# Pairwise bilinear layer: two more tiles in the ring of x, loaded inside tile 0, and a helper matrix placed in a working buffer

**Trace summary.** How to read it: one execution, slowest core, us unless ns; L and a number is a source line. 1 busy time by engine, 2 the same in 40 slices (tenths; PEclk the granted TensorE clock), 3 DMA queues, 4 the chain that set the end, 5 groups by cost and what they waited for, 6 DMA issues and landing times.

```text
span 249.4 us, 3909 instructions
## 1 busy us (share of the span) xinstructions
PE 212.5 (85%) x1300; PEld 170.4 (68%) x1324; DVE 168.3 (68%) x329; ACT 144.1 (58%) x238; POOL 184.6 (74%) x164
## 2 busy tenths in 40 slices
PE   7698799989898989999999999898989899997000
PEld 2476577868686868787777778686868687875000
DVE  5877976767685877767686767676858777688000
ACT  4678784766666576665665747666665766533000
POOL 7002999798997979797979797989979797768000
PEclk9679999999999999999999999999999999999755
DMA  6898597999999799999999999999999999999991
GB/s 221 263 355 347 227 342 322 410 367 413 416 412 412 319 413 392 424 426 412 416 444 409 441 412 434 420 423 417 426 408 415 424 438 421 430 426 428 425 392 73
DMA packets 15192, 96.12 MB, mean 385 GB/s; under 512 B 2117, under 2 KB 3141, under 8 KB 11589
## 3 DMA queue, kind: packets, MB, share of 16 engines
q1 hardware_dynamic: 14901, 95.57, 93.9%
q10 hardware_dynamic: 272, 0.31, 0.4%
HBM read 10.61 MB, written 85.20 MB: 384 GB/s over the span
## 4 chain that ended last, share of the span: by engine, by line
PE 52%; POOL 19%; issue 9%; ACT 7%; DMA 3%; DVE 2%; POOLq 1%; SPq 1%
PE slot L520 23%; PE slot L512 17%; POOL out_sb L273 12%; PE turned L504 10%; POOL x_parts L263 7%; ACT t_sb L345 6%; DMA b_sb<-in_L_rec_b_dram 2%; PE slot L550 2%; DMA bias_rows<-b_parts 1%; DVE out_sb L433 1%; POOLq L124 1%; SPq L214 1%; DVE x_parts L413 0%; ACT W_stack L317 0%; DVE x_stack L423 0%
## 5 line engine op out<-in xcount | busy, mean ns | idle before, releaser
L433 DVE TENSOR_TENSOR out_sb<-slot,x_sb 128x544 f32<-128x544 f32 (+18 forms) x306 | 153.2, 554 | 58.8 <-PE slot L520 55.7
L273 POOL TENSOR_TENSOR out_sb<-t_sb,x_sb 128x768 f32<-128x768 f32 (+3 forms) x94 | 120.0, 1300 | 31.8 <-ACT t_sb L345 29.3
L520 PE MATMUL slot<-W_stack,x_stack 128*128 128x512 f32 (+15 forms) x560 | 141.0, 362 | 0.0
L504 PE MATMUL turned<-ident_r,x_parts 128*128 128x128 f32 x400 | 102.4, 329 | 12.6 <-POOL x_parts L263 5.8
L512 PE MATMUL slot<-bias_rows,ones 128*128 128x512 bf16 (+1 forms) x312 | 105.3, 384 | 2.7 <-DMA bias_rows<-b_parts 1.2
L520 PEld LDWEIGHTS slot<-W_stack,x_stack 128*128 128x128 f32 x560 | 97.9, 193 | 12.0
L337 ACT ACTIVATE x_stack<-turned 128x512 fp32r<-128x512 f32 (+1 forms) x112 | 60.0, 551 | 53.4 <-PE turned L504 53.2
L504 PEld LDWEIGHTS turned<-ident_r,x_parts 128*128 128x128 f32 x400 | 75.3, 196 | 20.9 <-ACT x_stack L337 17.3
L263 POOL TENSOR_TENSOR x_parts<-x_sb,x_parts 128x448 fp32r<-128x448 f32 (+2 forms) x60 | 62.5, 1054 | 13.4 <-ACT x_parts L329 13.4
L345 ACT ACTIVATE t_sb<-slot 128x1024 f32<-128x1024 f32 x47 | 48.2, 1026 | 24.1 <-PE slot L520 22.2
L512 PEld LDWEIGHTS slot<-bias_rows,ones 128*128 128x128 bf16 x336 | 31.1, 97 | 20.9 <-issue 1.6
(11 more groups left out here) (19 smaller groups left out, 10.9 us busy)
## 6 DMA issues: line engine op xcount, KB each, us to landing
out_dram<-out_sb SPq DMA_DIRECT2D x12, 2816.0 KB, 13.7
out_dram<-out_sb SPq DMA_DIRECT2D x13, 1504.0 KB, 13.1
out_dram<-out_sb SPq DMA_DIRECT2D x13, 880.0 KB, 15.4
x_sb<-in_r_x_dram SPq DMA_DIRECT2D x16, 416.0 KB, 10.3
out_dram<-out_sb SPq DMA_DIRECT2D x3, 1280.0 KB, 6.8
out_dram<-out_sb SPq DMA_DIRECT2D x3, 720.0 KB, 5.8
out_sb<-in_L_rec_W_dram SPq DMA_DIRECT2D x4, 512.0 KB, 6.0
out_dram<-out_sb SPq DMA_DIRECT2D x3, 576.0 KB, 6.6
```

Of the source, the lines that this page charges most:

```text
L273: last = nc.gpsimd.tensor_tensor(out_sb[t % 2][:, a:a + w], t_sb[n % 2][:, at:at + w], x_sb[t % RING][:, i + 1:F, :].rearrange("p f d -> p ...
L433: last = nc.vector.tensor_tensor(out_sb[t % 2][:, a:a + w], slot[use_of(t, u) % SLOTS][:, at:at + w], x_sb[t % RING][:, i + 1:F, :].rearra ...
L504: done = nc.tensor.matmul(turned[j % T_BANKS][:, at:at + P], x_parts[t % 2][:, i, :, :].rearrange("p r d -> p (r d)"), ident_r[:, :], star ...
L520: done = nc.tensor.matmul(slot[use_of(t, u) % SLOTS][:, a:z], x_stack[t % 2][:, place[i] * P:(place[i] + 1) * P], W_stack[:, unit_at[u] + ...
```

**Timings so far.**

| | before |
|---|---|
| median of 3 runs | 250.15 us |
| profiled execution | 251.32 us |
| span of its trace | 249.4 us |
| PE busy | 212.5 us (85%) |
| DVE / ACT / POOL busy | 168.3 / 144.1 / 184.6 us |
| DMA packets | 96.12 MB, mean 385 GB/s |
| HBM read / written | 10.61 MB / 85.20 MB |
| load of x, issue to landing | median 10.3 us (x16, 416.0 KB each) |

**Computes.**

```python
# x: (2048, 26, 32) fp32, W: (325, 32, 32), b: (325, 32)
I, J = np.triu_indices(26, k=1)                        # 325 pairs i < j
t = einsum('bpd,ped->bpe', x[:, I, :], W) + b[None]    # (2048, 325, 32)
out = t * x[:, J, :]
```

**Modification.** The ring of x has six tiles in place of four. The first four are loaded as before; tiles 4 and 5 are loaded behind the seventh store of tile 0. The load behind the stores of tile t is then that of tile t + 6. `pick` gives up its buffer and becomes a view of the last six blocks of 128 columns of `x_stack[0]`.

```diff
-    SLOTS, T_BANKS, RING = 3, 2, 4
+    SLOTS, T_BANKS, RING = 3, 2, 6
+
+    AHEAD, AFTER = 4, 7
...
-        pick = sb("pick", [P, PARTS, 6, D], fp32r)
...
+        pick = x_stack[0][:, (F - 7) * P:].rearrange("p (c q d) -> p c q d", c=PARTS, q=6)
...
-            load_x(sp, 2)
-            load_x(sp, 3)
+            for t in range(2, AHEAD):
+                load_x(sp, t)
             for t in range(TILES):
-                for u, lo, hi in stores_of(t):
+                for n, (u, lo, hi) in enumerate(stores_of(t)):
+                    if t == 0 and n == AFTER:
+                        for k in range(AHEAD, RING):
+                            load_x(sp, k)
                     a, z = first_col(lo), first_col(hi)
```

**Estimate beforehand.** The DMA queues were taken to bound the kernel at its end; moving two loads (0.85 MB) into earlier idle time should take the whole 2.05 us off the end, other terms adding nothing, giving 248.1 us, range 247.3 to 249.3 us.

**Outcome.** The edit saved 0.78% of the run time.

The changed kernel takes 248.25 us (median of 4 runs, 248.21 to 248.54) against 250.15 us (median of 4 runs, 250.01 to 250.94). The ratio is 0.9922, with a 95% interval of 0.9896 to 0.9947: faster by 1.9 us.

What follows compares the result with a forecast made beforehand.

Steps and rivals of the forecast that it cites:

- The sum: From 84 us on the DMA engines have 0.85 MB less to move, and the whole 2.05 us should reach the end.
- The bytes fit into idle time ahead of tile 4: Behind tile 0's seventh store, 24 to 28 us has 2.4 us idle for 2.05 us of loads; 80 to 84 us keeps 1.5.
- The queue does not run dry at the last tile: Older stores queued when the last tile's stores start shrink from 3.4 to about 1.4 us of work, not to nothing.
- Matrix and ring cost nothing by their place: The matrix moved into the stack's free end adds no wait or instruction; the compute loop keeps its pace.
- the way to the other side: Loads delay tile 0's stores or late weights work; steady loop starts about 1 us later, 250.9 us; slower has chance 0.04.

**Why the prediction was right, and what it had not seen.**

**The main cause, shown.** The changed kernel is 1.9 us faster because two loads of x were moved from the stretch in which the DMA queue is always full to the stretch ahead of it, in which the queue had idle time. The kernel is bound by its DMA queue from the last moment at which the queue is nearly empty (share 0.08 in the microsecond from 83 us before the change), just ahead of tile 4's first store, to the end. Each load that stands behind this moment costs its transfer time, and the loads moved ahead of it cost nothing. Below, the rest is the span less the start of tile 4's first store, over one trace of each kernel, and the bytes are what the DMA engines moved in it:

| kernel | loads of x behind tile 4's first store | span, start of that store | rest | bytes in it |
|---|---|---|---|---|
| before | 8 | 249.4, 83.27 | 166.1 us | 67.5 MB |
| six tiles in the ring, loads in the old order | 8 | 247.1, 81.07 | 166.0 us | 67.5 MB |
| two loads moved, but to just behind tile 4 | 8 | 249.2, 82.42 | 166.8 us | 67.5 MB |
| one load moved into tile 0 | 7 | 248.7, 83.61 | 165.1 us | 67.1 MB |
| changed kernel: two moved into tile 0 | 6 | 246.6, 82.43 | 164.2 us | 66.7 MB |
| two loads moved to behind tile 0 | 6 | 247.8, 83.75 | 164.1 us | 66.6 MB |

A load fewer is about 1.0 us and 0.4 MB less. A load is 0.426 MB, and the changed kernel's queue moved 421 GB/s from 84 to 228 us, which makes 1.01 us. The third row is 0.7 us off its two neighbours at equal bytes. In its last 4 us the engines were busy for only 0.06 or 0.07, about the share of one engine of 16; why that end took longer isn't known.

**The sum: two loads are worth 2.05 us.** Right: the medians fell by 1.9 us, from 250.15 to 248.25, against a forecast of 248.1. With one load moved the ratio to the kernel before was 0.9960 (0.9931 to 0.9989), or 1.0 us (0.3 to 1.7). That the number came out so near is partly luck: the prediction took the start of tile 4's first store as fixed, and by the estimate from their spans both median runs had it at 82.1 us, while over the six traces it varied by 2.7 us.

**The bytes fit into idle time ahead of tile 4.** Right. The DMA share of 24 to 28 us rose from 0.39 to 0.91, and that of 80 to 84 us stayed (0.62, 0.63), as did that of the 4 us ahead of tile 4's first store (0.82, 0.81). The kernel with its two loads just behind tile 4's stores, which reached tile 4 at the same moment as the changed kernel (82.42 and 82.43 us), has 0.47 in 24 to 28 us. The idle stretch inside tile 0 is not needed for it: with both loads behind all stores of tile 0 the kernel also gained (ratio 0.9942, 0.9911 to 0.9973). What is needed is to be ahead of the last idle stretch, which ends at tile 4's first store: with the two loads just behind tile 4's stores the ratio was 1.0001 (0.9973 to 1.0029).

**The queue does not run dry at the last tile.** Right, and the size was near: 1.4 us of older stores were forecast to be left in it when the last tile's stores start. In the changed kernel the engines moved 0.451 x 4 + 0.416 x 8 + 0.129 x 4 + 0.010 x 5 = 5.70 MB from 228 us on. GpSimd's pair of products ended at 224.66 + 2.54 = 227.20 us, 0.80 us earlier, which at 421 GB/s is 0.34 MB more. Of these 6.04 MB the last tile's 5.32 MB are taken off: 0.72 MB, or 1.7 us.

**Matrix and ring cost nothing by their place.** Right within what was measured: with the loads put back into the old order and both kept, the ratio was 0.9986 (0.9958 to 1.0015), and with both kept and two loads just behind tile 4 it was 1.0001 (0.9973 to 1.0029). An effect of under 0.3% is not excluded.

**The loads would delay the start of the steady loop (the way to the other side).** It did not happen. The two loads are issued at 21.59 us. From the product that VectorE starts just ahead of that (at 20.29 us before, at 19.43 us after) to tile 4's first store it is 62.98 us before and 63.00 us after, so they delayed nothing that the loop waits for.

**What the prediction had not seen.** It took the compute loop's start as fixed. It isn't, and because the queue restarts at tile 4's first store, a slower front (what runs ahead of that store) makes the whole execution slower by the same time. Between the two traces it was 0.84 us, and a reader who compares only them would give the change 2.8 us. By the rows, most of it is one pair of instructions in tile 0. In the kernel before, VectorE's row for `x_parts` and the one behind it, and GpSimd's row (start, us):

```profile
19.10 1.26 DVE L413 TENSOR_TENSOR x_parts<-x_sb,x_parts 128x384 fp32r<-128x384 f32 x1
20.29 1.27 DVE L433 TENSOR_TENSOR out_sb<-slot,x_sb 128x608 f32<-128x608 f32 x2
```

```profile
19.07 0.88 POOL L263 TENSOR_TENSOR x_parts<-x_sb,x_parts 128x320 fp32r<-128x320 f32 x1 [13.38 <-ACT x_parts L329]
```

and in the changed kernel:

```profile
18.97 0.55 DVE L419 TENSOR_TENSOR x_parts<-x_sb,x_parts 128x384 fp32r<-128x384 f32 x1
19.43 1.28 DVE L439 TENSOR_TENSOR out_sb<-slot,x_sb 128x608 f32<-128x608 f32 x2
```

```profile
18.95 1.30 POOL L269 TENSOR_TENSOR x_parts<-x_sb,x_parts 128x320 fp32r<-128x320 f32 x1 [13.29 <-ACT x_parts L335]
```

The two start within 0.03 us of each other, and one of them is long: VectorE's before (1.26 against 0.55 us), GpSimd's after (1.30 against 0.88 us). VectorE's is on the chain that tile 0 hangs on. Its next instruction started at 20.29 us before and at 19.43 us after, 0.86 us apart; `x_parts` itself had started only 0.13 us apart (19.10 and 18.97 us). In the five traced kernels other than the changed one VectorE's instruction took 0.85 to 1.26 us, and it ended 0.41 or 0.42 us after GpSimd's had ended. The Trainium skill, page "SBUF — State Buffer", section "SBUF: two separate sides", says that VectorE and GpSimd share a pair of ports as an exclusive lock, which whoever starts first holds for the whole instruction while the other is blocked; a VectorE instruction with two inputs in SBUF takes it against a GpSimd instruction that reads SBUF. Both instructions here are of that kind, and the traces agree on one waiting for the other, with those 0.41 or 0.42 us. These two traces don't show the order deciding: GpSimd's record starts first in both kernels, by 0.03 and 0.02 us, and the loser differs.

It is not a merit of the change. With one load moved, and with two moved to behind tile 4, VectorE's instruction took 1.26 and 1.25 us again. And the median execution before, at 250.15 us, is 1.2 us shorter than the one that was traced (251.32 us).

**What to carry to other kernels.**

Look for the last moment at which the transfer queue that ends the kernel is empty or nearly so. From there on the end is the start of that moment's next transfer plus the bytes behind it, so a transfer moved ahead of it is worth its full time, one moved about behind it is worth nothing, and where exactly it goes ahead of it hardly matters while there is idle time. Cut each trace at that moment before comparing two of them: here the part behind it repeated within 0.1 us for two pairs of kernels with equal bytes (a third with equal bytes stood 0.7 us off), while the part ahead moved by 2.7 us. A share taken over a fixed stretch, such as 80 to 84 us, shifts with that moment too; take it over the microseconds ahead of it.

**What the runs showed of the hardware.**

**The front's length changes with the granted clock.** The first 20 us (us, busy by engine with instructions, PEclk, DMA share, GB/s) and the start of tile 4's first store: the kernel before, with that store at 83.27 us,

```profile
0.00:20.00 20.00, 15.68 (x56) 9.80 (x57) 14.39 (x25) 13.06 (x21) 5.61 (x11) 0.83 0.83 287
```

the larger ring with the loads of x in their old order, at 81.07 us,

```profile
0.00:20.00 20.00, 14.54 (x66) 9.18 (x68) 16.88 (x28) 14.60 (x23) 5.57 (x11) 1.00 0.84 291
```

and the kernel with both moved loads behind tile 0's stores, at 83.75 us:

```profile
0.00:20.00 20.00, 16.44 (x69) 10.09 (x71) 17.35 (x28) 15.07 (x23) 5.57 (x11) 1.00 0.84 288
...
24.00:28.00 4.00, 2.57 (x17) 1.96 (x15) 3.94 (x6) 2.50 (x5) 4.00 (x4) 0.96 0.81 312
28.00:32.00 4.00, 3.76 (x19) 3.73 (x19) 2.16 (x8) 1.55 (x3) 4.00 (x4) 0.50 0.80 317
32.00:36.00 4.00, 4.00 (x20) 3.19 (x20) 1.59 (x5) 1.92 (x4) 1.29 (x2) 0.68 0.76 264
```

A clock at full speed (2.4 GHz) through the first 20 us goes with a store 2.2 us earlier than at a mean of 0.83. In the third case the clock was full at first and then fell to half (1.2 GHz) in 28 to 32 us, after TensorE had been busy for 2.57 us of the 4 us before, and the lead was gone. The larger ring with the old order had TensorE busy for 2.58 us of the same 4 us and kept the full clock. From VectorE's product behind `x_parts` of tile 0 to tile 4's first store it is 66.2 us in this third kernel and 63.0 us in each of the other five. These are single executions of different kernels; that the clock is the cause of all of the difference wasn't tried by itself. The 31 runs of the kernel before on the other chip go the same way, by the mean clock of the whole span: 246.7 and 246.9 us at 0.964, 249.1 to 249.7 us at 0.955, and 251.0 to 251.5 us at 0.942 and 0.943.

**The transfer rate.** While the queue was full, the engines moved 421 GB/s over 144 us, nearly all of it stores. The Trainium skill, page "DMA: Bandwidth & Descriptors", section "Specifications", gives 435 GB/s as the ceiling of the fabric (the way into SBUF) and about 358 GB/s as the limit of the memory for one core. This trace, with one core at work, lies above the second and just below the first, and here the measured rate decides.
